# Turns of the identity on TensorE around the first two groups of an attention and LSTM layer

**Profile.** How to read it: one execution, slowest core, us unless ns; L and a number is a source line. 1 busy time by engine, 2 the same in 40 slices (tenths; PEclk the granted TensorE clock), 3 DMA queues, 4 the chain that set the end, 5 groups by cost and what they waited for, 6 DMA issues and landing times.

```text
span 556.1 us, 26674 instructions; the slowest of 8 cores (553.2 to 556.1 us)
## 1 busy us (share of the span) xinstructions
PE 504.3 (91%) x11041; PEld 437.4 (79%) x11041; DVE 460.3 (83%) x1694; ACT 358.3 (64%) x966; POOL 337.9 (61%) x401
## 2 busy tenths in 40 slices
PE   0598866899999999999999999999997999999993
PEld 0365434588888888888888888888896999999993
DVE  2878579989998998998998899899965787777775
ACT  0689545677777777777777777776774455555552
POOL 7256437898889889889889888988992000000000
PEclk9999968999999999999999999999999999999997
DMA  7920000000000000000000000000000221111111
GB/s 140 235 83 2 2 0 1 2 4 4 4 4 4 4 4 4 2 5 4 2 5 4 2 5 4 2 5 4 2 5 2 50 56 37 32 32 33 31 32 31
DMA packets 13005, 12.28 MB, mean 22 GB/s; under 512 B 2705, under 2 KB 12882, under 8 KB 12882
## 3 DMA queue, kind: packets, MB, share of 16 engines
q1 hardware_dynamic: 12450, 10.53, 8.6%
q10 hardware_dynamic: 432, 0.02, 0.0%
HBM read 6.34 MB, written 4.19 MB: 19 GB/s over the span
## 4 chain that ended last, share of the span: by engine, by line
PE 78%; DVE 10%; ACT 5%; issue 3%; POOL 1%; DVEq 0%; POOLq 0%; ACTq 0%
PE bank L1207 11%; PE bank L1221 11%; PE bank L1135 10%; PE bank L1200 9%; PE bank L1122 9%; PE bank L1275 6%; PE bank L1146 5%; PE bank L1154 4%; PE bank L1303 3%; DVE chunk_max L545 3%; PE bank L1169 2%; PE bank L1065 2%; PE bank L1175 1%; PE bank L1318 1%; ACT g_n L905 1%
## 5 line engine op out<-in xcount | busy, mean ns | idle before, releaser
L379 POOL TENSOR_TENSOR probs_lo<-probs 128x512 f16<-128x512 f32 x256 | 264.9, 1062 | 43.3 <-ACT probs L927 43.1
L545 DVE TENSOR_REDUCE chunk_max<-bank 128x1 f32<-128x512 f32 x256 | 174.0, 682 | 20.5 <-PE bank L1122 10.5
L927 ACT ACTIVATE probs<-bank 128x512 f32<-128x512 f32 x256 | 151.9, 595 | 22.2 <-PE bank L1135 21.2
L1122 PE MATMUL bank<-keys,queries 128*128 128x512 f16 x256 | 99.7, 390 | 6.2 <-DVE chunk_max L545 5.0
L1135 PE MATMUL bank<-queries,keys 128*128 128x128 f16 x1024 | 100.2, 221 | 1.6 <-ACT queries L921 1.6
L1221 PE MATMUL bank<-l_hi,U_lo 128*128 128x64 f16 x696 | 79.2, 193 | 0.0
L1221 PE MATMUL bank<-l_hi,U_hi 128*128 128x64 f16 x696 | 79.2, 193 | 0.0
L1221 PE MATMUL bank<-l_lo,U_hi 128*128 128x64 f16 x696 | 79.2, 193 | 0.0
L1221 PEld LDWEIGHTS bank<-l_lo,U_hi 128*128 128x128 f16 x696 | 62.6, 98 | 19.8
L1146 PE MATMUL bank<-vals,probs 128*128 128x66 f16 x1024 | 74.8, 195 | 0.2 <-ACT mix_q L931 0.2
L1221 PEld LDWEIGHTS bank<-l_hi,U_hi 128*128 128x128 f16 x696 | 64.5, 98 | 0.8
(11 more groups left out here) (212 smaller groups left out, 1436.2 us busy)
## 6 DMA issues: line engine op xcount, KB each, us to landing
x_all<-in_x_dram SPq DMA_DIRECT2D x16, 256.0 KB, 9.4
out_dram<-y_out SPq DMA_DIRECT2D x64, 64.0 KB, 2.1
V_raw<-in_L_ffn_V_i_dram SPq DMA_DIRECT2D x1, 256.0 KB, 8.8
U_raw<-in_L_ffn_U_i_dram SPq DMA_DIRECT2D x1, 256.0 KB, 8.3
V_raw<-in_L_ffn_V_c_dram SPq DMA_DIRECT2D x1, 256.0 KB, 7.5
U_raw<-in_L_ffn_U_c_dram SPq DMA_DIRECT2D x1, 256.0 KB, 7.7
V_raw<-in_L_ffn_V_o_dram SPq DMA_DIRECT2D x1, 256.0 KB, 6.9
U_raw<-in_L_ffn_U_o_dram SPq DMA_DIRECT2D x1, 256.0 KB, 6.4
```

The costliest lines, as they stand in the source:

```text
L379: pool.tensor_tensor(probs_lo[:, k % PARTS, :], probs[:, k % FULL, :], probs_top[:, k % FULL, :], ALU.subtract).then_inc(low_done, 1)
L545: V.tensor_reduce(chunk_max[:, c:c + 1], peak_bank(u, c)[:, :], AX.X, ALU.max).then_inc(peak_read, 1)
L927: A.activation(probs[:, k % FULL, :], score_ps[k % 2][:, :], ACT.Exp, bias=LN_SHIFT, scale=score_scale).then_inc(exp_done, 1)
L1122: E.matmul(peak_bank(u, c)[:, :], queries[:, u * P:(u + 1) * P], keys[:, c * CH:(c + 1) * CH], start=True, stop=True).then_inc(peak_scored, 1)
```

**Timings so far.**

| what | value |
|---|---|
| time, median of 3 runs | 558.8 us (557.36 to 559.65) |
| the profiled execution's own time | 557.92 us |
| its span on the slowest core (core 2) | 556.1 us (cores: 553.2 to 556.1) |
| mean granted TensorE clock of core 2 | 0.981 (cores: 0.976 to 0.987) |
| busy share PE, DVE, ACT, POOL | 91%, 83%, 64%, 61% |
| TensorE busy, 10 to 14, 14 to 18, 18 to 22, 22 to 26 us | 0.57, 2.03, 0.93, 2.59 us |
| granted clock 70 to 71, 71 to 72, 72 to 78, 78 to 79 us | 1.00, 0.59, 0.50, 0.99 |
| from one group's keys to the next on ScalarE (34.52 to 39.85) | 5.33 us |

**Computes.**

```python
# x: (8, 64, 64, 256); one image a core: N = 4096 tokens of C = 256 channels, d = 32
y = layernorm(x)                                  # over the channels
q, k, v = relu(y @ Wq + bq), relu(y @ Wk + bk), relu(y @ Wv + bv)
a = softmax(q @ k.T) @ v                          # 4096 x 4096 scores
x = x + relu(a @ Wo + bo)
t = x
x = t + lstm_like(layernorm(t))                   # a recurrence over the tokens in order,
                                                  # gates i, c, o from U (inputs) and V (state)
```

**Modification.** Three times in the opening, TensorE turns the 128x128 identity into bank 7: 10 times ahead of the turns of group 0, 14 times ahead of those of group 1, and 8 times behind them. Nothing reads the result, and no instruction waits for it other than by its order on TensorE.

```diff
+            def keep_awake(times):
+
+                for _ in range(times):
+                    E.transpose(first_peak_ps[:, 0:P], ident[:, :], ident[:, :])
+
             pe.wait_ge(edge_rows, 1)
             for t in range(-4, GROUPS + 4):
                 if t == GROUPS:
                     input_means()
+                if t == -1:
+                    keep_awake(10)
+                if t == 0:
+                    keep_awake(14)
                 if 0 <= t + 1 < GROUPS:
                     turn(t + 1)
+                if t == 0:
+                    keep_awake(8)
                 if t == -4:
                     turn_tops(v_ps, peaks, 1)
                     turn_tops_back(v_ps, peaks, 1)
```

**Estimate beforehand.** TensorE was taken as bound by its clock where the change acts, with ScalarE the limit behind the projections. ScalarE's idle 2.2 us less 0.5 us delay leaves 1.7 us: 558.8 - 1.7 = 557.1 us, range 554.9 to 559.5.

**Effect.** The kernel needs nearly the same time, 0.31% less.

| | before | with the change |
|---|---|---|
| time, median of 12 runs each | 558.69 us | 556.8 us |
| ratio to before, 95% interval | | 0.9969 (0.9959 to 0.998) |
| the profiled execution's own time | 557.92 us | 557.16 us |
| its span, slowest core | 556.1 us (core 2) | 555.3 us (core 4) |
| its span, mean of the cores | 554.73 us | 552.48 us |

The kernel became 0.31% faster, 558.69 x 0.0031 = 1.7 us, with an interval of 1.1 to 2.3 us; the two medians of the table lie 1.9 us apart. The forecast was 1.7 us.

The account below looks back on a forecast made before the run.

Parts of the forecast that it names:

- the clock would be high by the projections: Opening, TensorE: after almost ten microseconds of work nearly without a pause, the projections were expected at 2.4 GHz, not 1.2 GHz.
- 2.8 us would go from the products: First group's 36 projection products on TensorE: 2.8 us less at the higher clock, from 6.00 us towards a later group's 3.18.
- the ten turns would delay the path by 0.5 us: Ten identity turns at 0.25 us each: first group's turns start 0.5 us late, projections near 24.9 instead of 24.45.
- ScalarE limits what is kept: Behind the projections ScalarE is the limit, nearly full at 5.33 us a group, so not all of 2.8 us is kept.
- its idle time of 2.2 us is what can be won: ScalarE's idle time before the first keys and queries, 0.41 + 1.78 = 2.2 us, is what can be taken out.
- the rest only shifts forward: Opening and main loop behind it only shift forward by the 1.7 us; TensorE's pause near 68 to 72 us stays.
- way to the other side: Clock does not rise early; projections start near 25.9, still at the lower level; 1.45 us lost, 560.3 us.

**Why the prediction was right, and which of its terms were not.**

**The main cause.** The change lets TensorE run the first group's 36 projection products at its higher clock level, and these products stand on the path through the opening. Over the eight cores the time from the start of these products to the third group's turns fell from 5.31 to 3.23 us, and 1.89 us of that were still won at the start of the main loop. When the 12 of these products that make keys and queries were run twice, at the same high clock, the kernel took 559.06 us against 558.61 before, and the whole gain was gone.

**That the clock would be high by the projections: right.** On core 2 ten turns of the identity took 2.40 us, the fourteen behind the first group's turns 1.69 us. The rise came long before the projections: on five cores during the first group's own turns (1.70 us instead of 1.97 on core 2), on the other three during the fourteen. The Trainium skill, TensorE: Matmul & The Clock Gate, section "What's actually happening", says that "the default state is throttled, and activity releases the throttle". These rows agree with it, and so does the run with the ten turns alone, where on core 2 the first group's turns took 1.70 us and, behind a pause of 3.13 us, the second group's took 1.97 us.

**That 2.8 us would go from the products: near for core 2, too large for the chip.** The forecast took 6.00 - 3.18 us, lengths up to the last product's recorded end. From start to start core 2 gained 5.83 - 3.23 = 2.60 us. But core 2 was, with core 1, at the long end of the kernel before. There the cores took 4.84 to 5.83 us, because the clock rose on most of them while the products for keys and queries still ran. The mean is a gain of 2.08 us. One core's trace was read as if all eight were like it.

**That the ten turns would delay the path by 0.5 us: wrong in its size.** This is the step that failed. The forecast took 0.25 us a turn, the length of eight turns divided by eight, and started them at the end of the last instruction. The rows of after show them 2.19 us from their first start to the next instruction (12.11 to 14.30), 0.22 us each, and starting 0.08 us before the recorded end of the instruction ahead (11.92 + 0.27). The first group's turns so started 2.38 us behind the small turn of `top_row` (L1364), against 2.18 before. Then the risen clock gave the 0.2 us back: ScalarE's high parts followed at 4.12 us (16.04 - 11.92), against 4.18 (17.98 - 13.80). The first projections start 11.06 us behind VectorE's `top_row` copy on the mean, against 11.03: next to no delay. That a delay of the high parts runs on to the projections holds: on cores 5 and 6, where the clock rose only behind the first group's turns, the high parts came at 4.34 us and the projections at 11.07, against 4.18 and 10.92 on core 2 before.

**That ScalarE limits what is kept, and that its idle time of 2.2 us is what can be won: right in kind, too large for the chip.** Its waits of 0.41 and 1.78 us before the first keys and queries are gone, and core 2's high parts of the third group came 2.40 us earlier (17.90 to 15.50 behind the copy); the 0.2 us beyond the idle time is overlap of instructions that now follow one another at once. Over the eight cores these two waits were 1.70 us on the mean (the second 0.83 to 1.78 us), and the high parts came 1.89 us earlier. ScalarE's run from the third group's normalising on starts when VectorE has that group's shift ready, 11.38 us behind the copy before and 11.41 with the change: VectorE, which scales and splits the weights just before it, sets where the run begins. With half of the first group's products for keys and queries left out as well, these high parts started at the same 15.63 us and the ratio to before was 0.9975 (0.9956 to 0.9994): nothing more was to be had from TensorE.

**That the rest only shifts forward: right.** The gain was 1.89 us at the third group and 1.89 us at the start of the main loop. At the end of the span it was 2.16 us; the 0.3 us more are within the scatter and were not traced to a cause. TensorE's pause ahead of the main loop stays (on core 2 it waits 3.76 us up to 67.69, before 3.75 us up to 71.98), and so do low stretches of the clock behind it (mean granted clock 0.67 and 0.84 in the two windows from 70 to 90 us on core 2, 0.66 and 0.83 before).

So the sum, 2.2 - 0.5 = 1.7 us, met the measured 1.7 us (1.1 to 2.3) by luck, through two errors that cancelled: the idle time of 2.2 us was core 2's, where the mean of the cores was 1.7 us, and of the delay of 0.5 us there was 0.03 us. The forecast's way to the other side, low clock and 1.45 us lost, did not happen in any core of the profiled execution.

**What to carry to other kernels.**

Before filling idle time to hold the clock, find work on the path that runs at the lower level and ask which engine takes over as the limit once it is short; here ScalarE's idle time, not TensorE's saving, was the bound. Filling must reach up to the work that is to gain: in this kernel the ten early turns alone gave no gain that the times show, while the fourteen and eight behind them gave the gain without the ten. Read such a stretch on all cores and against an event near it: here the cores differed by 1.0 us in the stretch itself (4.84 to 5.83 us) and by 3.8 us in when they came to it (10.57 to 14.33 us), where the change is worth 1.7 us.

**What the runs showed of the hardware that was not expected.**

- The granted clock of 1.00 that the views print for the opening of the kernel before is no reading. On core 2 products of 512 columns started 0.43 us apart up to 29.2 us and 0.22 us apart from 31.2 us on; the trace's first record of the clock, at the higher level, starts at 30.2 us, and a view prints 1.00 where there is no record yet. Behind the first record the column can be used: in the run without the ten turns it is 0.50 from 25 to 28 us on core 2. Ahead of it the level is read from the spacing of equal instructions.
- The length of the last pause alone did not tell whether the clock stayed high. Pauses of 1.41 to 1.88 us ahead of the projections left it at its higher level on all cores with the change, and so did one of 2.07 us with half of the products for keys and queries left out (core 4). A pause of 2.90 us (without the ten turns, core 2) and one of 3.13 us (ten turns alone, core 2) were followed by instructions at the lower level. But with the ten turns alone core 4 came out of a pause of 3.13 us at the higher level (eight turns in 1.27 us) and lost it during these turns; the clock's record shows it rising at 17.1 us, in the pause, when the last turn had ended at 16.65.
- Eight turns take 1.97 us at the lower level when they start behind a pause and 1.91 us when they follow others at once, as the first one's start to the next is 0.27 us in place of 0.21. A reading of 1.91 us is therefore no sign of a rising clock: with the ten turns alone core 0 shows it, and its clock rose only at 28.5 us.
- A late transfer on one core (VectorE waited 1.70 us for its input in the run without the ten turns) lengthened a pause of TensorE to 2.90 us, and that core then lost the clock as well: from its projections to the third group's turns it took 4.92 us, against 3.23 on the others.
